# A graph network's first two plain convolutions: comparisons two steps ahead in four buffers, sums in four PSUM banks

**Trace summary.** The page is one execution under the profiler, slowest core; times in us unless marked ns, Lnnn a source line. Parts: engine busy times, 40 slices in busy tenths (PEclk is TensorE's granted clock), DMA queues, the critical chain, the costliest instruction groups (busy, mean ns, idle before and its releaser), DMA issues.

```text
span 8949.9 us, 146930 instructions
## 1 busy us (share of the span) xinstructions
PE 5641.2 (63%) x23750; PEld 3969.7 (44%) x23751; DVE 3031.1 (34%) x7227; ACT 1221.3 (14%) x2511; POOL 6366.8 (71%) x6737
## 2 busy tenths in 40 slices
PE   4667637677886778777786777744455444544555
PEld 2444436444453445444454444433444344433445
DVE  4445564322332233312243234522222223322222
ACT  2111036411121111111121111100000000000000
POOL 4777735477776777677776777757776777767776
PEclk8677669888998899889998888865555555655555
DMA  7999844333333333333333333311221112211221
GB/s 202 270 276 282 240 136 121 97 104 103 107 108 93 103 104 108 96 105 102 105 109 96 104 102 105 103 48 52 56 56 53 53 54 56 55 50 53 56 56 53
DMA packets 948126, 946.53 MB, mean 106 GB/s; under 512 B 414507, under 2 KB 681958, under 8 KB 947556
## 3 DMA queue, kind: packets, MB, share of 16 engines
q0 software_dynamic: 213248, 462.82, 18.6%
q1 hardware_dynamic: 626384, 393.18, 15.8%
q10 hardware_dynamic: 108436, 89.99, 3.1%
HBM read 799.72 MB, written 152.12 MB: 106 GB/s over the span
## 4 chain that ended last, share of the span: by engine, by line
POOL 35%; issue 27%; DMA 24%; PE 8%; DVE 4%; POOLq 1%; DVEq 1%; SPq 0%; ACT 0%; ACTq 0%
POOL rows L794 29%; DMA rows<-node_rows,idx 19%; POOL sums L794 5%; PE ps_big L1028 3%; DMA sums<-kv_rows,idx 3%; PE ps_seg L949 2%; DMA rows<-value_rows_by_edge 1%; POOLq L352 1%; PE ps_big L949 1%; POOL rows L823 0%; PE ps_mm L973 0%; PE ps_big L878 0%; PE ps_t L1016 0%; PE ps_t L961 0%; DVE gate L1716 0%
## 5 line engine op out<-in xcount | busy, mean ns | idle before, releaser
L794 POOL DMA_INDIRECT rows<-node_rows,idx x5488 | 5333.1, 972 | 1911.4 <-issue 1436.7
L1543 DVE SCALAR_TENSOR_TENSOR onehots<-iota_f,win_base,dst_ch 128x512 f32<-128x512 f32 x1722 | 1295.1, 752 | 4960.6 <-PE ps_seg L949 4784.0
L949 PE MATMUL ps_seg<-rows,onehots 128*128 x6864 | 1540.8, 399 | 1693.7 <-POOLq L785 1503.8
L949 PEld LDWEIGHTS ps_seg<-rows,onehots 128*128 128x128 f32 x6864 | 1348.4, 293 | 1880.0 <-issue 1875.2
L1028 PE MATMUL ps_big<-q_res,ident 128*128 (+1 forms) x1960 | 1167.3, 680 | 859.7 <-POOLq L785 835.5
L949 PEld LDWEIGHTS ps_seg<-onehots 128*128 128x128 f32 x7840 | 1122.6, 207 | 737.0 <-issue 520.4
L949 PE MATMUL ps_seg<-onehots 128*128 128x128 f32 x7840 | 1114.9, 289 | 181.7 <-DVE sums L1563 181.7
L1028 PE MATMUL ps_big<-rows,ident 128*128 (+1 forms) x1960 | 1133.0, 663 | 0.0
L1250 ACT ACTIVATE onehots<-ps_big 128x512 f32<-128x512 f32 x980 | 584.9, 597 | 3357.9 <-PE ps_big L1028 3357.9
L794 POOL DMA_INDIRECT sums<-kv_rows,idx x784 | 769.4, 981 | 249.8 <-issue 222.6
L1028 PEld LDWEIGHTS ps_big<-q_res,ident 128*128 128x128 f32 x1960 | 323.1, 206 | 950.3 <-issue 942.3
(11 more groups left out here) (205 smaller groups left out, 2511.1 us busy)
## 6 DMA issues: line engine op xcount, KB each, us to landing
q_res<-gates_by_edge SPq DMA_DIRECT2D x784, 256.0 KB
rows<-node_rows,idx POOLq DMA_INDIRECT x5488
rows<-dst_padded SPq DMA_DIRECT2D x196, 256.0 KB
value_rows_by_edge<-sums SPq DMA_DIRECT2D x196, 256.0 KB, 4.5
gates_by_edge<-gate ACTq DMA_DIRECT2D x196, 256.0 KB
rows<-value_rows_by_edge SPq DMA_DIRECT2D x196, 256.0 KB, 3.1
node_rows<-h_res ACTq DMA_DIRECT2D x49, 448.0 KB
sums<-kv_rows,idx POOLq DMA_INDIRECT x784
```

Source lines behind the costliest of these rows:

```text
L794: pool.indirect_dma_start(target[:, r, j, :], None, table, bass.IndirectOffsetOnAxis(ap=idx[:, half, r, j:j + 1], axis=0)).then_inc(rows_l ...
L949: last = nc.tensor.matmul(banks[u % len(banks)][:, 0:width], onehots[:, u, j, :], rhs(j), start=j == 0, stop=j == J - 1)
L1543: V.scalar_tensor_tensor(onehots[:, u, :, :], of_window_.rearrange("p (a n) -> p a n", a=1).to_broadcast([P, J, P]), win_base[:, ds(w, 1)] ...
```

**Timings so far.**

| | before |
|---|---|
| median of 3 runs | 8950.68 us (8941.48 to 8953.53) |
| profiled execution, own time | 8951.74 us |
| its span | 8949.9 us |
| GpSimd busy | 6366.8 us (71%) |
| TensorE matmuls busy | 5641.2 us (63%) |
| VectorE busy | 3031.1 us (34%) |
| ScalarE busy | 1221.3 us (14%) |
| mean granted clock of TensorE | 0.755 |

**Task.**

```python
def _gcn_conv(x, row, col, norm, W, b, n_nodes):
    h = x @ W
    msg = h[row] * norm[:, None]
    out = jax.ops.segment_sum(msg, col, num_segments=n_nodes)
    return out + b
...
norm = dinv[row] * dinv[col]
h = jax.nn.relu(_gcn_conv(x, row, col, norm, W1, b1, n))
out = jax.nn.relu(_gcn_conv(h, row, col, norm, W2, b2, n))
```

**Modification.** For the two convolutions (`is_far`) the sums use four PSUM banks, and the one-hots four buffers. VectorE's body of step s makes the comparison for step s+2 as soon as sum s-2 is done, then waits for sum s-1 and adds it. `far_marks` counts the one additional comparison in each such pass, and the wait of the attention pass for a free bank is written with its base, which is zero there.

```diff
-        seg_banks = lambda k: ps_seg + ps_big if isinstance(k, int) and k == 1 else ps_seg
+        seg_banks = lambda k: ps_seg + ps_big if isinstance(k, int) and (k == 1 or is_far(k)) else ps_seg
...
+        is_far = lambda k: isinstance(k, int) and CONV_PASS <= k < LIN_PASS
+        far_marks = lambda k: sum(is_far(n) for n in range(k)) if isinstance(k, int) else 0
...
-        onehot_no = lambda k, s: k * N_ONEHOT + s + (1 if isinstance(k, int) and k == 0 else N_ODD - N_ONEHOT + 1)
+        onehot_no = lambda k, s: k * N_ONEHOT + s + far_marks(k) + (1 if isinstance(k, int) and k == 0 else N_ODD - N_ONEHOT + 1)
...
                 elif len(banks) > 2:
 
-                    pe.wait_ge(agg_added, s - 3)
+                    pe.wait_ge(agg_added, n * N_AGG + s - 3)
...
-                each_step(pe, "pe", convolve, behind={1: conv_turn, 2: conv_sum})
+                each_step(pe, "pe", convolve, buffers=4 if is_far(k) else 2, behind={1: conv_turn, 2: conv_sum})
...
+            def mark_far(k, s, u, row, n):
+
+                mark_edges(k, s + n, (u + n) % 4, row.get(CHUNK_, CHUNKS - 1, n), row.get(WIN_, WINDOWS, n))
...
+                def convolve_far(s, u, turn, row):
+                    if is_first(s):
+                        mark_far(k, s, u, row, 1)
+                    else:
+                        dve.wait_ge(segsum_ready, sum_no(k) * N_STEP + s - 1)
+                    mark_far(k, s, u, row, 2)
+                    if not is_first(s):
+                        dve.wait_ge(segsum_ready, sum_no(k) * N_STEP + s)
+                        add_previous(k, s, u, row, D)
                 after, end_last = update_groups(k, start_conv, finish_conv, 2 if i < 2 else 4)
-                each_step(dve, "dve", convolve, after)
+                if is_far(k):
+                    each_step(dve, "dve", convolve_far, after, buffers=4)
+                else:
+                    each_step(dve, "dve", convolve, after)
                 end_last()
```

**Estimate beforehand.** The prediction took GpSimd's gathers to bound the kernel in the first two convolutions. Its terms summed as 8950.7 - 1.3 - 34 + 50 = about 8966 us, with a range of 8916 to 9016 us.

**Effect.** Change in run time: +0.42%.

| | before | after |
|---|---|---|
| median | 8948.99 us (8937.28 to 8953.53, 8 runs) | 8982.73 us (8976.89 to 8993.22, 8 runs) |
| ratio | 1 | 1.0042, 95% interval 1.0031 to 1.0053 |
| profiled execution, own time | 8951.74 us | 8965.22 us |
| its span | 8949.9 us | 8963.4 us |

The account below looks back on a forecast made before the run.

Parts of the forecast that it names:

- GpSimd sets the time: First two convolutions: a gather starts every 1.24 to 1.25 us, so 784 take about 977 us whatever VectorE and TensorE do.
- the last addition of a pass: End of each changed pass: the last addition no longer stands 0.67 us behind a comparison, saving 1.3 us in two passes.
- The ordinary comparison: First two convolutions: it now straddles a gather's start, losing perhaps 0.1 to 0.2 us per chunk, 392 chunks, say 50 us.
- The prediction's way to the other side: Comparison ends before the next gather or starts inside it; only the gain stays, about 8916 us; faster had chance 0.25.
- most second steps' meetings go: Chunks with two steps: most meetings of the second step's comparison with a gather's start go, about 34 us back in two passes.

**Why the prediction was right, and where its sum was not.**

The forecast was slower, 8966 us, with a range of 8916 to 9016; measured were 8982.73 us against 8948.99. The direction and the mechanism that makes the kernel slower held. The size was too small by half, 15 us forecast and 34 measured, and that it came no farther off is partly luck, since two wrong terms, of 34 and 17 us, had opposite signs. The claim was also a weak one: the range was 100 us wide, and slower, at over 0.2%, had a chance of only 0.40.

**The main cause.** In the two convolutions the end is set by GpSimd's gathers, one every 1.25 us. A gather takes 0.94 us, but when VectorE's 0.75 us comparison, which reads two tensors from SBUF, is already running as it starts, it is held up. The change put the addition ahead of the comparison, so the comparison came 0.4 us later and often lay across the start of the next gather. In the two convolutions' passes over the edges, of 784 gathers each, such meetings of a comparison and a gather's start rose from 125 to 313, the gathers held up from 110 to 261, their cost from 31.3 to 64.8 us, and the two passes from 994.1 and 1002.3 us to 1013.7 and 1013.6. With only the order of the two instructions changed, in two buffers and two banks, the kernel took 8973.12 us against 8943.1, and with everything but the order 8937.93. With the order of the change and the node numbers read from PSUM, so that only one tensor input came from SBUF, it took 8913.77.

The Trainium skill, page "SBUF — State Buffer", section "Who interferes with whom", says that a VectorE instruction with two SBUF inputs contends with a GpSimd instruction that reads SBUF, and one with at most one SBUF input, outside its 2-port modes, does not. The runs agree, with the gathers, whose row numbers lie in SBUF, as the GpSimd instructions: from 6000 to 7800 us their mean was 990 ns with two inputs and 948 ns with one.

**That GpSimd sets the time, 977 us for a pass of 784 gathers, and that the path from sum to sum, which the change shortens, wasn't the one that counts: right.** With the hold-ups nearly gone, by the node numbers in PSUM, the passes took 979.9 and 982.2 us. The matmuls' wait for VectorE's additions from 6000 to 7800 us fell from 49.8 to 30.2 us, and their wait for gathered rows grew from 861.3 to 890.9 us. The four buffers and banks with the old order gave a ratio of 0.9996 (0.9987 to 1.0005) to the kernel before: nothing.

**That the last addition of a pass, no longer behind a comparison, saves 1.3 us in two passes: not shown.** The stretches from the last gather of a pass to the first of the next shortened by 0.9 and 1.9 us, but with the order alone, which puts the last addition first too, they were 22.1 and 29.9 us against 22.4 and 29.8 before. Where the 2.8 us come from stays open.

**The ordinary comparison, estimated to come 0.2 to 0.4 us later, to lie across a gather's start and to lose 0.1 to 0.2 us in each of the 392 chunks of two passes, 50 us: a good place, a loss too large.** The comparison stood 0.46 us behind the addition and about 0.4 us later than before, the top of the estimate. But not every chunk pays. A chunk's first or only comparison held a gather up 191 times instead of 44, by 0.23 us on average, and its meetings cost 44.6 us instead of 11.4: 33.2 us more. The prediction's way to the other side, a comparison that still ends before the next gather, is what happened in part of the rest. Where the loop turns, every fourth step, registers are loaded between addition and comparison; there the comparison began 2.19 us behind the addition (6411.03 to 6413.22 us) and ended 0.01 us before a gather.

**That most second steps' meetings go, 34 us back: wrong, and this is the term that failed.** It took nearly the whole excess of the gathers, 40 us in two passes, for meetings with the second comparison of chunks that have two steps; they were 19.9 us before. And none of it came back: after the change they cost 20.2 us. Put side by side in order, of the 66 second comparisons that held a gather up before, 24 did so no longer, but 39 others did in their place. Two such pairs show one way in which that happens. A second comparison began 0.24 us ahead of a gather at 6870.12 us in the kernel before, where the first of its pair had held nothing up. In the changed kernel the first, at 6873.24 us, held its gather up by 0.29 us (1.23 us instead of 0.94), so the next gather came later by as much, and the second, at 6874.83 us, again lay 0.29 us ahead of its start at 6875.12. The term shifted the comparisons against gather starts that were taken as fixed, while each meeting shifts the starts behind it. This covers only a part: in 25 of the 70 pairs whose second comparison held a gather up after the change, the first had done so too (10 of 66 before), and in the other 45 what brought it there stays open. Without the term the sum would have been 8950.7 - 1.3 + 50 = 8999 us, with the measured 33.2 us of loss in place of the 50 us 8983 us. The two errors, 34 us of gain that didn't come and 17 us of loss that didn't either, left the forecast 17 us low.

**What to carry to other kernels.**

When GpSimd's gathers set the time, look for each VectorE instruction with two SBUF inputs at where it lies against the gathers' starts, before freeing it from a wait: of an engine with slack, when it runs can matter more than how long it takes. Putting one of the two inputs into PSUM took the hold away altogether and was worth 0.34% here, with comparisons in the place that cost 0.42% with both in SBUF. And don't subtract meetings by shifting one engine against the old positions of the other, since each meeting moves what follows.

**What the runs showed of the hardware.**

A gather that meets a comparison ends a fixed time after it. The comparison of 6847.72 us ended at 6848.47 and the gather of 6847.92 at 6849.29, 0.82 us later; the comparison of 6924.28 us ended at 6925.03, the gather of 6924.71 at 6925.84, 0.81 us later. In the two passes of the changed kernel this was 0.81 to 0.83 us for all 279 gathers that started at least 0.11 us behind a comparison's start and over 0.12 us before its end. Worked out from these, an estimate: such a gather has done the first 0.12 of its 0.94 us when it is stopped, so one that starts less than 0.12 us before the comparison's end should lose nothing; none that did took over 0.95 us.

The hold goes the other way too, but only within a narrow strip. Comparisons that start inside a gather, at 0.37 to 0.49 us into it, take their usual 0.75 us. When a gather starts 0.03 to 0.10 us behind a comparison, it is the comparison that becomes longer, and the gather takes its usual time; from 0.11 us on it is the gather. Two pairs from the timeline of the changed kernel:

```profile
6024.59 0.75 DVE L1546 SCALAR_TENSOR_TENSOR onehots<-iota_f,win_base,dst_ch 128x512 f32<-128x512 f32 x1 [1.90 <-issue]
6024.70 1.45 POOL L797 DMA_INDIRECT rows<-node_rows,idx  x1 [0.30 <-issue]
...
6724.94 0.82 DVE L1546 SCALAR_TENSOR_TENSOR onehots<-iota_f,win_base,dst_ch 128x512 f32<-128x512 f32 x1 [1.90 <-PE ps_seg L952]
6725.03 0.94 POOL L797 DMA_INDIRECT rows<-node_rows,idx  x1 [0.30 <-DMA rows<-node_rows,idx]
```

In the changed kernel's two passes 27 comparisons took 0.76 to 0.82 us, all with a gather that starts 0.03 to 0.10 us behind them, and the longer the later it starts. With the node numbers in PSUM none took over 0.75 us. The Trainium skill, page "SBUF — State Buffer", section "SBUF: two separate sides", says that whichever starts first has the shared ports for the whole instruction. For a comparison that starts at least 0.11 us ahead the traces bear that out; for the gather's recorded 0.94 us they don't, as comparisons that start inside it are not held up.

The additions read one tensor from PSUM and one from SBUF, and one that lay across a gather's start cost nothing (6848.60 to 6848.88 us in the kernel before, the gather of 6848.71 us took 0.94 us). In that kernel's two passes 235 additions lay so without a comparison beside them, and none of their gathers took over 0.96 us. What remains over 0.945 us in the gathers of the kernel with the numbers in PSUM is 27 gathers of over 0.97 us in the two passes, 19 of them in the second, whose groups also go through the layer normalisation on VectorE; which instruction held each was not tried.
